# The maximum of q taken from q's broadcast row, and the second small transfer given up

### What does this kernel compute?

```python
h = jnp.maximum(_layernorm(x), 0.0)
# first layer: x' = x + L0(h, wq, wk, adj, bm)
q = jnp.einsum('c,bcn->bn', wq, h)
k = jnp.einsum('c,bcn->bn', wk, h)
scores = q[:, None, :] + k[:, :, None]
scores = jnp.where(scores > 0, scores, 0.01 * scores)
att = jax.nn.softmax(scores, axis=-1)
agg = jnp.einsum('bcn,bmn->bcm', h, att)
out = relu(jnp.einsum('oc,bcm->bom', adj, agg) + bm[None, :, None])
# second layer, on h2 = relu(layernorm(x')): x'' = x' + L1(h2, adj, W_lang, W_grav, W_V, W_O, ...)
```

### What does the change do?

The second transfer and the maximum over four columns ahead of it are gone, for every batch but the first, whose small maximum is still made and goes through TensorE as before. The queue waits for one write where it waited for two before it issues the read. The read is 1024 numbers wide instead of 1152, and on VectorE the maximum of q is taken over the 512 numbers of the row that comes back, not over 128.

```diff
-        qk_rows = sb("qk_rows", [P, 2 * N + P])
+        qk_rows = sb("qk_rows", [P, 2 * N])
...
-        qk_scratch = nc.dram_tensor("qk_scratch", [1, 2 * N + P], f32)
-        q_part, k_part, top_part = slice(0, N), slice(N, 2 * N), slice(2 * N, 2 * N + P)
+        qk_scratch = nc.dram_tensor("qk_scratch", [1, 2 * N], f32)
+        q_part, k_part = slice(0, N), slice(N, 2 * N)
...
             def write_qk(c):
                 sp.wait_ge(s.qk_done, FT * (c.n + 1))
-                sp.dma_start(qk_scratch[0, 0:2 * N].rearrange("(s p j) -> p s j", p=P, j=FT), qk[:, :, :],
+                sp.dma_start(qk_scratch[0, :].rearrange("(s p j) -> p s j", p=P, j=FT), qk[:, :, :],
                              allow_slow_non_contiguous=True).then_inc(s.qk_out, 16)
-                sp.wait_ge(s.q_top_done, c.n + 1)
-                sp.dma_start(qk_scratch[0, top_part].rearrange("(p s) -> p s", s=1), q_top[:, :],
-                             allow_slow_non_contiguous=True).then_inc(s.qk_out, 16)
 
             def read_qk(c):
-                sp.wait_ge(s.qk_out, 32 * c.n)
+                sp.wait_ge(s.qk_out, 16 * c.n)
                 sp.dma_start(qk_rows[:, :], qk_scratch[0, :].partition_broadcast(P)).then_inc(s.qk_in, 16)
...
             def rows_of(c):
                 dve.wait_ge(s.qk_in, 16 * c.n)
-                max_of_q(c, qk_rows[:, top_part])
+                max_of_q(c, qk_rows[:, q_part])
...
-            top_q(batch(1))
...
-                top_q(a)
...
-                if adj:
-                    top_q(a)
```

### What did one profiled run look like?

The page is one execution under the profiler, slowest core; times in us unless marked ns, Lnnn a source line. Parts: engine busy times, 40 slices in busy tenths (PEclk is TensorE's granted clock), DMA queues, the critical chain, the costliest instruction groups (busy, mean ns, idle before and its releaser), DMA issues. The chain is left out here.

```text
span 1239.5 us, 17496 instructions
## 1 busy us (share of the span) xinstructions
PE 1115.9 (90%) x6175; PEld 980.3 (79%) x6175; DVE 886.5 (72%) x2418; ACT 754.5 (61%) x1400; POOL 73.3 (6%) x107
## 2 busy tenths in 40 slices
PE   9979889898988898988898888899888998889998
PEld 6868777787877787778787777787777787878886
DVE  6757767668776678766678777678766677776575
ACT  5546665656666566666566666657665566656463
POOL 0000000000000000000000000000000000000000
PEclk9998989998999999988999999999998998889989
DMA  6111232221231222321222221222331312221221
GB/s 221 37 32 17 69 70 38 61 63 52 71 72 28 71 58 57 71 70 29 71 54 60 71 71 32 68 63 53 71 71 28 72 46 67 71 58 42 48 41 51
DMA packets 60022, 74.21 MB, mean 60 GB/s; under 512 B 25120, under 2 KB 33568, under 8 KB 59936
## 3 DMA queue, kind: packets, MB, share of 16 engines
q1 hardware_dynamic: 59936, 73.10, 24.3%
HBM read 56.04 MB, written 17.05 MB: 59 GB/s over the span
## 5 line engine op out<-in xcount | busy, mean ns | idle before, releaser
L343 PE MATMUL banks<-h2t_hi,ug_hi 128*128 128x256 f32 x320 | 121.8, 381 | 111.9 <-DVE v_lo L978 111.8
L343 PEld LDWEIGHTS banks<-h2t_hi,ug_hi 128*128 128x128 f32 x320 | 86.1, 269 | 121.6 <-DVE v_lo L978 121.6
L1029 DVE TENSOR_REDUCE q_max<-qk_rows 128x1 f32<-128x128 f32 x31 | 8.9, 286 | 174.6 <-DMA qk_rows<-qk_scratch 174.6
L344 PE MATMUL banks<-h2t_lo,ug_hi 128*128 128x256 f32 x320 | 114.8, 359 | 0.0
L345 PE MATMUL banks<-h2t_hi,ug_lo 128*128 128x256 f32 x320 | 113.9, 356 | 0.0
L692 ACT ACTIVATE a_col<-qk,q_bias 128x4 f32<-128x4 f32 x32 | 9.5, 297 | 167.3 <-DVE q_bias L1033 167.3
L934 POOL TENSOR_TENSOR rstd<-var_eps,minus_half 128x2 f32<-128x2 f32 x64 | 49.2, 769 | 1026.6 <-DVE var_eps L991 1026.6
L675 ACT ACTIVATE h<-xt,shift,rstd 128x512 f32<-128x512 f32 x128 | 97.4, 810 | 5.3 <-DVE shift L1008 3.4
L343 PE MATMUL banks<-m_hi,h2t_hi 128*128 128x512 f32 x256 | 100.3, 392 | 0.0
L344 PE MATMUL banks<-m_lo,h2t_hi 128*128 128x512 f32 x256 | 100.2, 391 | 0.0
L368 PE MATMUL banks<-pw_hi,gt_hi 128*128 128x512 f32 x248 | 99.1, 400 | 1.2 <-DVE pw_lo L1076 1.1
(11 more groups left out here) (220 smaller groups left out, 3202.7 us busy)
## 6 DMA issues: line engine op xcount, KB each, us to landing
qk_rows<-qk_scratch SPq DMA_DIRECT2D x31, 576.0 KB, 5.1
xt<-in_x SPq DMA_DIRECT2D x32, 512.0 KB, 6.5
out_x<-result SPq DMA_DIRECT2D x31, 512.0 KB, 5.7
wcat<-rinv_scratch SPq DMA_DIRECT2D x31, 256.0 KB, 4.7
stage_b<-norm_scratch SPq DMA_DIRECT2D x31, 256.0 KB, 3.9
stage_a<-in_wl SPq DMA_DIRECT2D x4, 256.0 KB, 4.5
stage_b<-in_wg SPq DMA_DIRECT2D x1, 1024.0 KB, 8.1
yn<-in_wo_t SPq DMA_DIRECT2D x2, 256.0 KB, 8.6
```

Source lines behind the costliest of these rows:

```text
L343: nc.tensor.matmul(dst, lh, rh, start=(starts and n == 0), stop=False, skip_group_check=onto)
L344: nc.tensor.matmul(dst, lh, rl, start=False, stop=False, skip_group_check=onto)
L1029: nc.vector.reduce_max(q_max[:, :], q_row, AX_X).then_inc(s.q_max_done, 1)
```

### What were the times without the change?

| | us |
|---|---|
| median of three runs | 1239.87 |
| lowest, highest | 1239.12, 1242.07 |
| profiled execution, its time | 1241.23 |
| its span on the core | 1239.5 |
| TensorE busy (matmul) | 1115.9 (90%) |
| VectorE busy | 886.5 (72%) |
| ScalarE busy | 754.5 (61%) |
| mean granted clock of TensorE | 0.938 |

### What was expected?

VectorE's stop for the q and k broadcast, and TensorE's wait behind it, bound the kernel. VectorE gains 166 us, TensorE 112 + 60 = 172; less new small waits, 1239.9 - 158 = 1082 us, range 1060 to 1125.

### What happened to the run time?

Faster: a run takes 14.2% less time than it did.

The changed kernel takes 1064.67 us (median, 1063.07 to 1066.23) against 1240.63 us in the same runs for the kernel before: a ratio of 0.858, with a 95% interval of 0.857 to 0.859, so 176 us less. The profiled execution has a span of 1065.1 us.

A forecast was written before the change was run, and what follows sets the result against it.

The forecast's parts named there:

- the end is set where TensorE's Ug projection waits for the low half of V: Ug projection on TensorE: 111.9 us of idle time put there, behind VectorE's 174.6 us stop for the q and k broadcast.
- the read would go out at least 7.2 us earlier: Broadcast read of q and k: without the q_top write, landing after 9.2 against 2.0 us, issued at least 7.2 us earlier.
- its landing time, which the forecast left as it was: Broadcast read of q and k: its own 4.9 us from issue to landing stay.
- VectorE's mean stop: VectorE's stop for the broadcast of q and k: 5.8 us in each of 30 turns, should all but vanish.
- the read is late because it waits for the second write: SyncE's queue: the broadcast read waits for both writes, q and k after 2.0 us, q_top after 9.2 us.
- TensorE's sum: TensorE's possible gain: at most 112 us of waits and some 60 us for slow Ug matmuls, 172 us in all.
- the one taken off at the end: Both engines nearly full: a few microseconds taken off the gain for new small waits, leaving 158 us.
- The longer maximum: VectorE's maximum over 512 instead of 128 columns: 0.4 us more, less 0.15 us for the dropped small maximum, each turn.
- The rival: DRAM delays the q and k write alone as long as both; only 8 us of longer maximum left, 1248 us; slower 0.03.

### Why was the prediction right?

1082 us was forecast, in a range of 1060 to 1125, and 1064.67 us were measured.

The main cause, stated outright: the second small transfer, 128 numbers of 4 bytes written next to each other into DRAM, is not confirmed for 7.8 us (median of 31), though in one turn of the kernel before the records of its pieces end within 1.1 us of its issue. Until then the broadcast read of q and k is held back; VectorE stops for the read, TensorE for VectorE. With that transfer alone put back into the changed kernel, the time was 1285 us; with the same transfer put back, but its numbers written 64 bytes apart, it landed after 2.6 us and the time was 1065 us. The landings in the kernel before and then in the changed one (count, KB each, median us to landing):

```profile
qk_rows<-qk_scratch SPq DMA_DIRECT2D x31, 576.0 KB, 5.1
...
qk_scratch<-qk SPq DMA_DIRECT2D x31, 4.0 KB, 2.3
qk_scratch<-q_top SPq DMA_DIRECT2D x31, 0.5 KB, 7.8
```

```profile
qk_rows<-qk_scratch SPq DMA_DIRECT2D x31, 512.0 KB, 4.0
...
qk_scratch<-qk SPq DMA_DIRECT2D x31, 4.0 KB, 2.4
```

Point by point:

- That the end is set where TensorE's Ug projection waits for the low half of V, behind VectorE's stop for the read, was right. VectorE's stop went from 174.6 to 0.9 us, TensorE's wait from 111.8 us to none.
- That the read would go out at least 7.2 us earlier was too much, and its landing time, which the forecast left as it was, fell too. The 7.2 us were taken from one turn, where the small transfer landed after 9.2 us; its median is 7.8 us. From the write of q and k to the read it took 8.5 us before and takes 2.5 us after (medians of 31), 6.0 us less. The read itself lands 1.1 us sooner (4.0 against 5.1 us); why is open, but not because it is narrower: with the small transfer put back it was as narrow and took 5.2 us. Together it is 7.1 us, still more than the 5.8 us of VectorE's mean stop. That the two errors nearly cancel is luck.
- That the read is late because it waits for the second write was only half of it. With the transfer still issued, but not waited for, the read went out early (2.5 us after the write of q and k, median of 31), landed after 12.4 us instead of 4.0, and the kernel took 1277.6 us. The change drops the wait and the transfer together, so the forecast held; for the wait alone the same reasoning would have failed.
- TensorE's sum was right in both its parts, 112 us of waits and some 60 us of slow matmuls. Its idle time fell from 1239.5 - 1115.9 = 123.6 us to 1065.1 - 1050.4 = 14.7 us, by 108.9; its busy time fell by 1115.9 - 1050.4 = 65.5 us, since the Ug matmuls, which had run at a granted clock of 0.50 (1.2 GHz) after the wait, now run at 1.00 (2.4 GHz). The Trainium skill, "TensorE: Matmul & The Clock Gate", section "What's actually happening", names these two levels, the low one for an idle and the high one for a busy TensorE; the trace agrees, with 0.50 behind the wait and 1.00 where TensorE is busy throughout. Since a span is idle and busy time, it is no proof that 108.9 and 65.5 add up to the 174.4 us by which the spans differ; that each came near its forecast is one.
- The term that was mis-sized is the one taken off at the end: from 172 us I went down to 158, for new small waits of two engines nearly full. With it, the forecast gain was 16 us short of the 174.4: 14 us from this term, and 5.5 us more from the slow matmuls less 3.1 us from the waits. The new waits of TensorE in the trace are 1.6 us for the low half of h, and 2.2 instead of 1.1 us for the low half of P: some 3 us, not 14. TensorE is nearly full now, busy for 99% of the span, and sets the time; VectorE is not: it is busy for 84% and still stops 75.2 us for K transposed. TensorE's waits (us in all, times, longest), before and then after:

```profile
PE banks L343 <- DVE v_lo L978: 111.8, 40, 6.1
...
PE banks L368 <- DVE pw_lo L1076: 1.1, 1, 1.1
```

```profile
PE banks L365 <- DVE pw_lo L1073: 2.2, 1, 2.2
PE banks L340 <- DVE h_lo L1010: 1.6, 1, 1.6
```

- The longer maximum was put into the sum as 0.25 us a turn net of the small one, 8 us. In the kernel before, the longer maximum alone cost 11 us (1250.9 against 1239.8, an interval of 7 to 15 us). In the changed kernel TensorE has only 14.7 us of idle time left, and 31 turns of the longer maximum do not show in it: VectorE's stop for K transposed, which lies in the same turn, fell from 81.7 to 75.2 us. That this slack takes it up is read from the two traces; no run took the longer maximum out of the changed kernel.
- The rival, that the write of q and k alone would land as late as the two together, is out: it lands after 2.4 us (median of 31).

VectorE's waits in the two kernels (us in all, times, longest), first before, then after:

```profile
DVE q_max L1029 <- DMA qk_rows<-qk_scratch: 174.6, 30, 8.3
DVE kt_lo L978 <- ACT kt_hi L736: 81.7, 30, 4.6
```

```profile
DVE kt_lo L975 <- ACT kt_hi L733: 75.2, 30, 4.2
...
DVE q_max L1026 <- DMA qk_rows<-qk_scratch: 0.9, 1, 0.9
```

The first stop is all but gone; the second, which TensorE's work ahead of it sets (ScalarE, which makes the high half first, waits for TensorE there 30 times, 33.9 us in all), is nearly as long as before, and it is the reserve in which VectorE's 8.6 us of added busy time (886.5 to 895.1) can vanish.

### What carries over to other kernels?

Look at each transfer's time to landing by itself, whatever its size: here 0.5 KB took over 5 us longer to land than the 4 KB issued just ahead of it, and that transfer, once a turn, cost a seventh of the time before (176 of 1240.6 us). Where small results go through DRAM, try giving each partition 16 bytes (1079.8 us here), or writing the pieces 64 bytes apart (1065.2 us), before trying to hide or reorder the transfer: taking away only the wait brought nothing (1277.6 us), nor did another queue (1275.1 us). And when one wait feeds a TensorE wait of a few microseconds, count the slow matmuls after it as well: here they were 65 of 174 us.

### What did the runs show of the hardware that I had not expected?

- 128 pieces of 4 bytes that go into 512 adjacent bytes of DRAM land after 7.8 us (8.9 us into a scratch of their own); the same pieces 64 bytes apart after 2.6 us; 128 pieces of 16 bytes into 2 KB after 3.0 us. In one turn of the kernel before, the engines' records end 1.1 us after the issue, and 8 us of silence follow. That such neighbouring writes are finished one after the other in memory would fit (8 us over 128 pieces are 63 ns each, an estimate), but no run shows it. The Trainium skill, "DMA: Bandwidth & Descriptors", section "Anatomy of one DMA — SWDGE (gpsimd) path", gives a fixed cost of about 2 us for transfers that GpSimd issues, most of it the receipt of the write from the target memory. The transfers here are issued by SyncE; the 2.4 us of the q and k write come near that figure, and for adjacent 4-byte pieces the measured 7.8 us decide.
- Such a transfer also holds back a read that does not wait for it, and from another queue too: 512 KB landed after 12.4 us, with the transfer from ScalarE's queue after 12.2 us, where they take 4.0 us without it. In one turn the read trickled at 10 to 31 GB/s for some 6 us of this. Whether the transfer engines or the memory hold it is open.
